# The first graph layer multiplies the adjacency with x itself and applies W1 to a chunk's sums

### What is the reference?

```python
# N = 4096 nodes, F = 128 features, all float32; adj is 4096 x 4096
def _gwnn_layer(features, wavelets, wavelets_inv, W, filt):
    xw = features @ W
    spec = wavelets_inv @ xw
    spec = filt[:, None] * spec
    return wavelets @ spec
h1 = relu(_gwnn_layer(x, adj, adj, W1, f1))
x  = layernorm(x + _gwnn_layer(h1, adj, adj, W2, f2))
x  = layernorm(x + concat([x, adj @ x], axis=1) @ weight)
x  = layernorm(x + gated_layer(x, adj, adj, ...))      # gates * adj * adj, then @ messages
x  = layernorm(x + two_swish_layers(x, adj, W3, b3))   # two more products with adj
```

### Which lines change?

Before, x comes in transposed (`xt`) at the start, TensorE multiplies each chunk by W1 in float32, and the product is split into `y`; the rows of x are loaded later for the residual. Now the rows of x are loaded at the start, in the same four pieces between the first four adjacency steps, and split into `y` straight from the buffer. W1 is applied after pass 1, where TensorE had only transposed a chunk's sums: (adj @ x) @ W1 in place of adj @ (x @ W1).

```diff
-            if p in (0, 2, 5):
+            if p in (2, 5):
                 return flat(rows[:, :, :])
...
             for ic in range(NC):
-                sp.dma_start(x_T[:, ic * CH:(ic + 1) * CH], xt[:, ic * CH:(ic + 1) * CH]).then_inc(s_xt[ic], 16)
+                sp.dma_start(x_chunk(0, ic), x[:, ic * CB:(ic + 1) * CB, :]).then_inc(s_x[ic], 16)
                 load(STREAM[ic])
...
             def project(p, k):
 
-                if p == 0:
-                    pe.wait_ge(s_xt[k], 16)
-                    if k:
-                        pe.wait_ge(s_y, k)
-                elif p == 2:
+                if p == 2:
                     pe.wait_ge(s_zrelu, nth("relu_z", p, k))
...
-                if p in (1, 3, 4):
+                if p in (3, 4):
                     transposes(lambda b: blk(z_T, b))
...
-                elif p == 0:
-                    by_node((x_T_chunk(p, k), w1[:, :]))
+                elif p == 1:
+                    by_node((z_T, w1[:, :]))
...
             stages = {
-                0: {0: [project]},
                 1: {2: [project, query_key_weights]},
...
-            pe.wait_ge(s_w1, 16)
...
             def y_high(p, k):
 
-                if p in (0, 2, 5):
+                if p == 0:
+                    act.wait_ge(s_x[k], 16)
+                elif p in (2, 5):
                     act.wait_ge(s_rows, nth("rows", p, k, PER_CHUNK["rows"][p] - 1))
...
-                if p == 4 and k == 0:
-                    dve.wait_ge(s_x, 16)
...
-            pool.wait_ge(s_alo, STEPS * NC)
-            pool.dma_start(x_rows[:, :, :], x).then_inc(s_x, 16)
```

More of the change, by code:

```diff
@@ L65 @@
 PER_CHUNK = {
-    "rows": {0: 1, 1: 1, 2: 1, 3: 1, 4: 2, 5: 5, 6: 1, 7: 1, 8: 1},
+    "rows": {1: 1, 2: 1, 3: 1, 4: 2, 5: 5, 6: 1, 7: 1, 8: 1},
     "x_T": {4: 1, 5: 1},
@@ L244, in build @@
         s_small = sem("small_loaded")
-        s_w1, s_x = sem("w1_loaded"), sem("x_loaded")
-        s_xt = [sem(f"xt_loaded{i}") for i in range(NC)]
+        s_w1 = sem("w1_loaded")
+        s_x = [sem(f"x_loaded{i}") for i in range(NC)]
         s_a = [sem(f"a_loaded{i}") for i in range(LOADS)]
@@ L484, in project @@
                 if p == 1 and k == 0:
+                    pe.wait_ge(s_w1, 16)
+                if p == 3 and k == 0:
                     pe.wait_ge(s_id, 1)
                     pe.wait_ge(s_small, SMALL)
-                if p in (1, 3, 4):
+                if p in (3, 4):
                     transposes(lambda b: blk(z_T, b))
@@ L849, in split_biases @@
                     dve.wait_ge(s_small, SMALL)
-                    dve.wait_ge(s_rows, nth("rows", 0, NC - 1))
+                    dve.wait_ge(s_rows, nth("rows", 1, NC - 1))
                     dve.memset(bupd_rows, 0.0).then_inc(s_zeroed, 1)
```

### Where does the old version spend its time?

One profiled execution on the slowest core, in us unless ns is written; L12 is line 12 of the kernel. 1 busy time (PEld: TensorE's weight loads), 2 busy tenths in 40 slices (PEclk: granted clock), 3 DMA queues, 4 the chain that ended last, 5 costly groups with the idle time before them and its releaser, 6 DMA issues. The chain is left out here.

```text
span 1675.8 us, 19307 instructions
## 1 busy us (share of the span) xinstructions
PE 1612.4 (96%) x7674; PEld 769.1 (46%) x7674; DVE 1225.9 (73%) x1187; ACT 1111.3 (66%) x790; POOL 59.8 (4%) x49
## 2 busy tenths in 40 slices
PE   7999999999999998999999899999998999999987
PEld 4444444444444444444554444444443444444443
DVE  6866538653766488657889698989989896454897
ACT  5667747764777476756667587787968685354753
POOL 2000000000000000000000000101000100000001
PEclk9999999999999999999999999999999999999999
DMA  9979798979799888996778355554545897665894
GB/s 369 413 295 386 287 406 358 377 284 385 315 391 426 338 316 347 367 351 261 301 288 312 128 201 177 178 198 175 203 170 197 335 370 289 247 248 178 350 338 162
DMA packets 68426, 490.85 MB, mean 293 GB/s; under 512 B 7808, under 2 KB 7968, under 8 KB 9328
## 3 DMA queue, kind: packets, MB, share of 16 engines
q1 hardware_dynamic: 67104, 485.00, 75.3%
q0 software_dynamic: 1088, 4.56, 0.8%
q10 hardware_dynamic: 144, 0.07, 0.0%
HBM read 420.38 MB, written 69.21 MB: 292 GB/s over the span
## 5 line engine op out<-in xcount | busy, mean ns | idle before, releaser
L948 DVE SCALAR_TENSOR_TENSOR a_lo<-a_ring,a_hi 128x2048 f16<-128x2048 f32 x332 | 750.7, 2287 | 303.2 <-ACT a_hi L750 298.9
L750 ACT ACTIVATE a_hi<-a_ring 128x2048 f16<-128x2048 f32 x332 | 627.7, 1905 | 290.5 <-PE spare L552 155.1
L552 PE MATMUL acc<-a_hi,y_hi 128*128 128x512 f16 x1584 | 475.9, 381 | 6.0 <-ACT a_hi L750 4.0
L552 PE MATMUL acc<-a_hi,y_lo 128*128 128x512 f16 x1584 | 476.1, 382 | 0.0
L564 PE MATMUL acc<-a_lo,y_hi 128*128 128x512 f16 x1584 | 419.0, 380 | 14.5 <-DVE a_lo L948 9.6
L564 PEld LDWEIGHTS acc<-a_lo,y_hi 128*128 128x128 f16 x1584 | 154.2, 98 | 207.2 <-DVE a_lo L948 15.1
L552 PEld LDWEIGHTS acc<-a_hi,y_lo 128*128 128x128 f16 x1584 | 155.8, 98 | 189.1 <-issue 4.1
L552 PEld LDWEIGHTS acc<-a_hi,y_hi 128*128 128x128 f16 x1584 | 155.4, 98 | 189.3 <-issue 8.1
L970 DVE SCALAR_TENSOR_TENSOR gates<-gates,a_ring 128x1024 f32<-128x1024 f32 x128 | 155.8, 1217 | 33.5 <-ACT gates L780 33.3
L763 ACT ACTIVATE a_hi<-gates 128x1024 f16<-128x1024 f32 x128 | 134.8, 1053 | 41.2 <-DVE gates L970 41.0
L957 DVE TENSOR_TENSOR a_lo<-gates,a_hi 128x1024 f16<-128x1024 f32 x128 | 155.5, 1215 | 0.0
(11 more groups left out here) (103 smaller groups left out, 686.5 us busy)
## 6 DMA issues: line engine op xcount, KB each, us to landing
a_ring<-adj_dram SPq DMA_DIRECT2D x332, 1024.0 KB, 7.3
saved_squares<-squares SPq DMA_DIRECT2D x64, 1024.0 KB, 12.4
a_ring<-saved_squares SPq DMA_DIRECT2D x64, 1024.0 KB, 4.8
x_T<-xt_dram SPq DMA_DIRECT2D x4, 512.0 KB, 8.2
x_rows<-x_dram POOLq DMA_DIRECT2D x1, 2048.0 KB, 12.9
out_dram<-x_rows POOLq DMA_DIRECT2D x3, 512.0 KB, 3.0
out_dram<-x_rows SPq DMA_DIRECT2D x2, 256.0 KB, 2.0
w<-W_dram POOLq DMA_DIRECT2D x2, 64.0 KB, 5.4
```

The lines of the kernel that those rows point to most:

```text
L552: mm = pe.matmul(sums[:, h * BANK:(h + 1) * BANK], blk(y[:, y_pass % 2, :], st.j0 + s), slot(a_hi, st)[:, s, h * BANK:(h + 1) * BANK], sta ...
L750: act.activation(slot(a_hi, st), loaded(st), ACT.Copy, scale=2.0 ** A_EXP).then_inc(s_ahi, 1)
L948: dve.scalar_tensor_tensor(out=slot(a_lo, st).rearrange("p s c -> p (s c)"), in0=loaded(st).rearrange("p s c -> p (s c)"), scalar=2.0 ** A ...
```

### What were the times without the change?

| what | value |
|---|---|
| median of 3 runs | 1675.72 us (1674.57 to 1676.96) |
| span of the profiled execution | 1675.8 us |
| TensorE matmul busy | 1612.4 us, 96% |
| VectorE busy | 1225.9 us, 73% |
| ScalarE busy | 1111.3 us, 66% |
| loads of adjacency steps | 332 of 1 MB, median 7.3 us from issue to landing |
| load of x in columns (`x_T`) | 4 of 512 KB |
| load of x in rows (`x_rows`) | 1 of 2048 KB, 12.9 us |

### Did it help?

Run time stayed within half a per cent, down by 0.2%.

The changed kernel takes 1672.99 us (median of 10 runs, 1669.78 to 1675.48) against 1675.97 us before (10 runs, 1674.34 to 1678.49). The ratio is 0.998, with a 95% interval from 0.997 to 0.9989: 3.0 us faster by the medians, where 7.8 us were forecast. The time lies inside the forecast range, the gain is 0.38 of the forecast one.

What follows compares the result with a forecast made beforehand. TensorE was taken to bound the kernel from 36 us on, with loads nearly as slow. Saving 10.5 us by the first spare product, less 2.7 for three added products, gave 7.8: 1668.0 us, range 1663.5 to 1673.0.

Steps and rivals of the forecast that it cites:

- not of 10.5: At the first "spare" product of pass 1: start at 89.9 us in place of 100.45, so 10.5 us saved.
- the first product with W1, which the forecast had hidden in a wait for loads: After pass 1, first of four added products: its extra 0.9 us was to be hidden in the wait for loads.
- The first step starts at about 9.2 us.: Start of pass 1: without the first projection the first step starts at about 9.2 us, not 11.56, 2.4 earlier.
- The fourth load lands at 18.6 us and that doesn't move.: Start of pass 1: the fourth step's load lands at 18.6 us, before and after the change.
- The loads then come 2.67 us apart, so that the twenty-ninth lands at 85.4 and the first spare product starts at 89.9.: Pass 1 after the fourth load: 1.05 MB at 392 GB/s per step, 2.67 us; first spare product at 89.9, not 100.45.
- the 3.7 us in which TensorE waited for the second chunk's `y_lo`: Early pass 1: 3.7 us of TensorE idle time, blamed on its own projections, was to go with them.
- The added product costs 0.9 us each, and 2.7 us of it show.: After pass 1: four transposes of 1.04 us become products of about 1.95, 3.6 in all; the last three give back 2.7.
- Loading x once frees the queue where TensorE wasn't waiting and brings nothing.: Later load of the x rows, now dropped: the queue is freed where TensorE wasn't waiting, gain nothing.
- Starved by loads, TensorE loses its clock: First 28 steps: ten at half speed would add 26 us, giving 1694 us; called unlikely, chance of a slower kernel 0.04.

### Why was the prediction right in direction and wrong in size?

**The measured outcome and its main cause.** The kernel became 3.0 us faster (ratio 0.998, 0.997 to 0.9989), forecast were 7.8. Taking the four projections of x away from TensorE gave it a lead of 5.0 us, not of 10.5, at the first "spare" product, the first piece of work for the next pass, behind 29 steps (95.5 us against 100.4). The products with W1 that were added after pass 1 took 2.9 of it back by the end of the pass (294.1 against 296.2: 2.1 left). The lead was small mainly because the loads of the adjacency came late once, about 40 us in, held back by 15 small loads of weights and biases: TensorE stood idle for 1.7 us before the twelfth step. Just behind that stood a second limit, VectorE's conversions of y between the splits. After the twelfth step TensorE needs 2.59 us for a step and the loads come every 2.49, so TensorE is the slower side and can't make the lost time up. And the first product with W1, which the forecast had hidden in a wait for loads, was not hidden. With 12 of the small loads and the y conversions moved away together the lead was 9.1 us (91.3 against 100.4) and the time 1669.98 us.

**"The first step starts at about 9.2 us."** Right: 9.26. ScalarE converts x at 4.8 us, and the step waits for its load and split alone.

**"The fourth load lands at 18.6 us and that doesn't move."** Right: its split starts at 18.61 us in place of 18.59.

**"The loads then come 2.67 us apart, so that the twenty-ninth lands at 85.4 and the first spare product starts at 89.9."** This is the step that failed. It took the mean rate of a stretch for the spacing of every load and let TensorE wait for each. The 392 GB/s behind the 2.67 us was read from the kernel before, between 36 and 60 us, and there it was the pace of TensorE: the splits of that kernel, the twelfth at 44.34 us for one, waited for TensorE to free a buffer. What the loads can do is seen after the change: one every 2.49 us. And in the trace they come late once and quickly afterwards: the twelfth split starts at 44.3 us, not at 18.6 + 8 x 2.67 = 40.0. From 46.25 us TensorE is the slower side. The difference to the forecast adds up: 4.3 us for the late twelfth load; 2.0 us since the product with W1 and the small one behind it (75.35 to 77.36 us) were not hidden in waits for loads; 0.6 lost in the twelfth step on a late low half; less 17 x 0.08 = 1.4, as a step is 2.59 us and not 2.67. That is 5.5 us, and 89.9 + 5.5 = 95.4, where 95.5 was measured.

**What made the loads late.** With 12 of the 15 small loads issued from 105 us on in place of 23, and nothing else moved, the adjacency loads moved 6.05 MB between 27 and 42 us in place of 4.51, the twelfth split started at 40.7, TensorE's waits about 46 us went, the first spare product came 1.4 to 2.3 us earlier (93.2 us), and the kernel took 1670.56 us against 1672.81. The same edit in the kernel before brought nothing (first spare product at 100.7 us in place of 100.4; ratio 0.9996, 0.9983 to 1.0009): there, held up by its own projections, TensorE was behind the loads, and the twelfth split waited for TensorE with and without the edit. So the cost of the small loads was no property of theirs alone; the change uncovered it. The Trainium skill, in "DMA: Bandwidth & Descriptors", section "Issuing engines are not separate DMA queues", says that DMAs of the scalar, sync and gpsimd engines run on the same 16 DMA engines and interleave. The trace agrees: the small loads, issued by GpSimd, took 25.7% of the engines' time between 27 and 42 us, with 0.89 MB of the 5.42.

**A limit that the prediction didn't look for.** It priced what the change removed from TensorE, and left the other engines' work between the splits out. It put the 3.7 us in which TensorE waited for the second chunk's `y_lo`, the low half of y, down to TensorE's own projections. But that `y_lo` starts at 22.74 us before and at 22.76 after: it stands behind the fourth split, which waits for its load. Then VectorE makes one `y_lo` ahead of each `a_lo`, the low half of a step, and a pair takes it 3.34 us from start to start, so three steps take 3.34 us in place of 2.59, 2.2 us in all. Moving the conversions alone brought nothing (1672.62 against 1672.81 us, first spare product at 94.6 both times), since the late loads then took over the wait; with the small loads moved as well they brought the first spare product from 93.2 to 91.3 us. That is near the 89.9 of the forecast, though for another reason: in that kernel TensorE sets the pace and nothing of the added product is hidden.

**"The added product costs 0.9 us each, and 2.7 us of it show."** The price is right: 1.95 us in place of 1.04. The lead fell from 5.0 to 2.1 us over the three later chunks, and from 5.8 to 2.4 in a second trace of the changed kernel. With W1 left out (the sums only transposed) pass 1 was done at 290.5 us in place of 293.7 to 294.1. That the first of the four would be hidden in a wait for loads was wrong: TensorE waited for none there.

**"Loading x once frees the queue where TensorE wasn't waiting and brings nothing."** The trace bears it out: before the change the 2 MB load was issued at 238.2 us and took 12.9 us, and between 236 and 252 us TensorE is busy for all 16.0 us in both kernels, at 356 GB/s of loads before and 141 after.

**"Starved by loads, TensorE loses its clock" (the way to a slower kernel).** It didn't happen: the granted clock is 1.00 in every window from 0 to 900 us, and from 13.9 us on the matmuls come at full-speed spacing.

**What stays open.** Pass 1 ends 2.1 to 2.5 us earlier by two traces, the medians say 3.0 and 4.0 us. The rest is one to two microseconds, and the runs don't place it. The kernel before, with its small loads moved, ended pass 1 at 297.0 us in place of 296.2, so the milestone itself may scatter by about 0.8. And one stretch at half clock, as from 646.8 to 653.6 us in the execution of before (granted clock 0.50), costs up to 3.4 us, an estimate from its 6.8 us. The span of the first profiled execution, 7.6 us shorter, owes its larger part to half-clock stretches in the execution of before: its lead goes from 1.8 us to 8.0 between 635 and 823 us, where the granted clock of before was 0.97 and 0.93 and that of after 1.00. The changed kernel's second trace and the kernel before with its small loads moved are 3.2 us apart at the same instruction. That the span agrees with the forecast of 7.8 is an accident.

### What carries over to other kernels?

When work is taken off the busiest engine at the start of a kernel, walk the first steps one by one with every engine in its own order, since two or three limits of nearly the same pace stand behind the one removed, and a mean rate of loads hides a hole of a few microseconds. If the busiest engine afterwards is the slower side again, time that it loses in the first steps is never made up, and small loads that were free before should go where the ring of buffers is full. A rate of loads read where TensorE set the pace is TensorE's rate, and says nothing of how fast loads can come. Compare milestones inside the trace (a named instruction before and after the stage), not the ends of two traces: here the ends differed by 7.6 us and the change was worth 2 to 4.

### What did the runs show of the hardware?

**Half speed at a full granted clock.** The first step of the changed kernel ran its matmuls of 512 columns 0.43 us apart (10.09 and 10.94 us for the third and the fifth), the level of 1.2 GHz, and from 13.92 us on 0.22 apart, though the granted clock of the window from 0 to 12 us reads 1.00. TensorE had done nothing before 9.26 us. So a granted clock of 1.00 doesn't say that the first matmuls after idleness are fast; their spacing does.

**A hole among the small loads.** The rate of all queues of the changed kernel, 20 to 50 us, in 40 slices of 0.75 us:

```profile
GB/s 459 393 415 437 393 459 393 448 415 404 437 404 404 393 393 415 393 421 432 383 372 382 366 306 87 93 306 404 448 371 448 382 470 393 437 437 426 437 393 470
```

It falls to 87 and 93 GB/s from 38.0 to 39.5 us, while the last two small loads are on their way (issued at 30.6 and 31.1 us, landed 8.5 and 10.3 us later). In these 1.5 us the queue of the small loads took 66.2% of the 16 engines' time for 0.05 MB, and the queue of the adjacency 17.5%. All four traces with the change and the 15 loads at 23 us have the hole, down to 44 to 87 GB/s, between 37 and 40 us; the two with 12 of them moved have none between 20 and 50, and the window from 27 to 42 us has 415 GB/s in place of 361. In the kernel before the rate dips to 56 GB/s at 35 us, but with the small loads moved it still dips, to 98 GB/s at 33.5 us and 44 at 37, so that dip can't be put down to them. Which of these loads makes the hole was not tried.

**The rate of loads.** One core drew 420 GB/s or more over long stretches: a step of 1.05 MB every 2.49 us. The Trainium skill, in "DMA: Bandwidth & Descriptors", section "Where 436 GB/s comes from", gives 435 GB/s for the ports and about 358 GB/s for the memory's share of a core, says that the latter binds for transfers from HBM, and calls a measured 425 GB/s near the rate of the ports. The trace agrees with the measured figure and not with the limit of 358, by which a step would take 2.9 us, an estimate from the page's figure; the measurement decides.
